# Moving the token transposes and the router of a mixture-of-experts block to another PSUM bank, with one exponential over two banks and a step order for each engine

**Profile.** The page is one execution under the profiler, slowest core; times in us unless marked ns, Lnnn a source line. Parts: engine busy times, 40 slices in busy tenths (PEclk is TensorE's granted clock), DMA queues, the critical chain, the costliest instruction groups (busy, mean ns, idle before and its releaser), DMA issues. The chain is left out here.

```text
span 234.6 us, 4879 instructions
## 1 busy us (share of the span) xinstructions
PE 206.7 (88%) x1678; PEld 146.5 (62%) x1678; DVE 139.5 (59%) x453; ACT 139.3 (59%) x300; POOL 104.9 (45%) x272
## 2 busy tenths in 40 slices
PE   7788686898889899799998988899969899989697
PEld 2554434446656577677786766578738667667374
DVE  1348675555566686697656586767574565364331
ACT  2555647787866775585859866768945343522131
POOL 3455795654765644636354364255431252041100
PEclk9799979999999999999999999999999999999999
DMA  2669100000000000000000000000000000000000
GB/s 46 133 111 189 35 0 0 4 0 0 3 0 3 0 4 0 1 27 0 3 22 1 3 0 4 22 0 3 1 22 3 22 4 0 22 0 4 22 1 22
DMA packets 12625, 4.34 MB, mean 19 GB/s; under 512 B 6276, under 2 KB 12472, under 8 KB 12600
## 3 DMA queue, kind: packets, MB, share of 16 engines
q1 hardware_dynamic: 12104, 3.94, 8.3%
q10 hardware_dynamic: 496, 0.09, 0.2%
HBM read 2.98 MB, written 1.05 MB: 17 GB/s over the span
## 5 line engine op out<-in xcount | busy, mean ns | idle before, releaser
L756 ACT ACTIVATE EB_<-sc_ps 128x512 f32<-128x512 f32 x64 | 34.7, 595 | 17.0 <-PE sc_ps L546 16.9
L664 PE MATMUL hidden_ps<-XTT,keys_sb 128*128 128x256 f32 x128 | 34.3, 391 | 1.0 <-ACT HR L794 0.9
L649 PE MATMUL moe_ps<-val_sb,HWT 128*128 128x128 f32 x256 | 34.4, 277 | 0.8 <-DVE HWT L1077 0.7
L649 PEld LDWEIGHTS moe_ps<-val_sb,HWT 128*128 128x128 f32 x256 | 31.1, 191 | 2.4 <-DVE HWT L1077 1.7
L1077 DVE TENSOR_TENSOR HWT<-hidden_ps,HR 128x512 f32<-128x512 f32 x32 | 22.0, 688 | 17.5 <-ACT HR L794 8.6
L794 ACT ACTIVATE HR<-hidden_ps 128x512 f32<-128x512 f32 x32 | 19.1, 597 | 22.0 <-PE hidden_ps L664 22.0
L546 PE MATMUL sc_ps<-HLT 32*128 32x256 f16 x256 | 19.7, 271 | 7.9 <-ACT EB_ L756 5.1
L425 PE MATMUL hidden_ps<-idle_sb 128*128 128x512 bf16 x86 | 24.6, 412 | 1.2 <-DVE idle_sb L837 1.2
L664 PEld LDWEIGHTS hidden_ps<-XTT,keys_sb 128*128 128x128 f32 x128 | 21.8, 190 | 5.5 <-ACT HR L794 2.0
L546 PEld LDWEIGHTS sc_ps<-HLT 32*128 32x128 f16 x256 | 10.4, 93 | 16.8 <-issue 11.4
L560 PE MATMUL attn_ps<-EB_,PA 128*32 128x256 f32 x256 | 18.0, 401 | 1.2 <-ACT EB_ L756 1.2
(11 more groups left out here) (201 smaller groups left out, 426.5 us busy)
## 6 DMA issues: line engine op xcount, KB each, us to landing
X<-in_x SPq DMA_DIRECT2D x8, 128.0 KB, 7.7
out<-OB SPq DMA_DIRECT2D x8, 128.0 KB, 1.8
keys_sb<-in_L_ffn_keys SPq DMA_DIRECT2D x1, 512.0 KB, 7.9
val_sb<-in_L_ffn_values SPq DMA_DIRECT2D x1, 512.0 KB, 9.5
w_sb<-in_L_attn_W SPq DMA_DIRECT2D x1, 256.0 KB, 2.6
...
```

The source lines that it names most:

```text
L649: last = mm(moe_ps[:, t * C:(t + 1) * C], HWT[:, k % 4, t * P:(t + 1) * P], val_sb[:, k, :], start=(k == 0 and t == 0), stop=(k == EB - 1) ...
L664: last = mm(hidden_ps[0][:, i * N:(i + 1) * N], keys_sb[:, k * EPB:(k + 1) * EPB, :].rearrange("p e h -> p (e h)"), XTT[:, b % 2, :], star ...
L756: fn(EB_[:, h, :, :].rearrange("p t n -> p (t n)"), sc_ps[i][:, :], ACT.Exp, scale=1.0 / math.sqrt(DK)).then_inc(s_prob, 1)
```

**Timings so far.**

| what | value |
|---|---|
| time, median of 2 runs | 238.0 us (237.91 to 238.09) |
| profiled execution, its own time | 236.44 us |
| its span, first to last instruction | 234.6 us |
| mean granted clock of TensorE in it | 0.985 |
| TensorE busy | 206.7 us, 88% of the span |
| VectorE, ScalarE, GpSimd busy | 139.5, 139.3, 104.9 us |

**Reference program.**

```python
# 1 convolutional self-attention over the 256 tokens of an image
f, g, h = x @ Wf + bf, x @ Wg + bg, x @ Wh + bh          # 16 wide
t = gamma * (softmax(f @ g.T) @ h) @ Wv + bv + x
# 2 attention on cos, 8 heads of 16; y = layernorm(t)
c = cos(y + theta); p = cumprod(c); p[..., 0] = prod(c[..., 1:])
attn = softmax(p @ p.T / sqrt(16)) @ p                   # per head
x1 = layernorm(y + attn @ W_comb.T + b_comb) * g1 + be1
# 3 feed-forward on 8 channels, 512 hidden
q = cos(x1[..., :8]) * cos(phi)
t = t + layernorm(x1 + relu(q @ W1.T + b1) @ W2.T + b2) * g2 + be2
# 4 mixture of 32 experts of 32, the two best of a token
u = layernorm(t); s = sigmoid(u @ expert_sel.T); w = top2(s)
out = t + einsum(relu(u @ keys), w, values)
```

**Modification.** The changed kernel makes the two score banks one tile of two banks, and one exponential of 1024 columns reads both heads of a pair, where two of 512 did. Its semaphore counts pairs, not heads. The token transposes and the router's scores are written to `ffn_ps`, where `moe_ps` was. So `moe_transpose` has no wait for the sum of the batch before; `moe_spread`, now the first to write `moe_ps`, has it; and `ffn_transpose` of batch b waits for the router's exponential of batch b-1, where it waited for that batch's feed-forward sum. ORDER has a part of its own for each of the four engines. The layernorms stay on VectorE, with their roots on GpSimd. Number and kind of the matmuls and of the fillers are the same; seven filler steps stand behind the last `moe_output`, where there were four.

In TensorE's new order the tail reads: `attn_context1` of batch 7, `moe_spread` and `moe_pair0` of 4, `attn_turn` 7, `moe_pair1` 4, `attn_back` and `attn_combine` 7, a filler, `moe_transpose` 5, `moe_pair2` 4, `moe_select` 5, a filler, `ffn_transpose` 6, `moe_pair3` 4, `ffn_hidden0` 6, a filler, `ffn_hidden1` 6, `moe_output` 4, `ffn_output` 6, a filler, `moe_spread` 5 and its first three pairs, `moe_transpose` 6, `moe_pair3` 5, `moe_select` 6, a filler, `ffn_transpose` and `ffn_hidden0` 7, a filler, `ffn_hidden1` 7, `moe_output` 5, `ffn_output` 7, `moe_spread` and `moe_pair0` 6, two fillers, two pairs, a filler, `moe_transpose` and `moe_select` 7, `moe_pair3` 6, a filler, `moe_output` 6, a filler, and then batch 7's experts.

```diff
--- before.py
+++ after.py
@@ -26,47 +26,105 @@
 
 
 ORDER = {
...
-    "conv_output": (17, 37, 50, 84, 112, 151, 190, 239),
...
-    "attn_transpose": (36, 58, 92, 139, 177, 213, 246, 278),
-    "attn_pair0": (39, 59, 93, 142, 180, 218, 247, 282),
...
-    "attn_context1": (52, 83, 122, 163, 201, 238, 263, 300),
...
-    "ffn_norm": (70, 99, 152, 192, 226, 253, 279, 314),
...
-    "ffn_cos": (77, 115, 161, 204, 234, 267, 289, 325),
-    "ffn_transpose": (87, 126, 167, 210, 240, 274, 294, 334),
...
-    "ffn_output": (103, 159, 188, 224, 269, 290, 321, 345),
-    "norm_second": (104, 160, 189, 248, 283, 295, 322, 346),
-    "norm_third": (111, 169, 198, 250, 288, 305, 331, 350),
-    "moe_transpose": (121, 178, 212, 261, 296, 318, 338, 355),
-    "moe_select": (128, 183, 215, 264, 298, 319, 339, 356),
-    "moe_topk": (140, 184, 221, 265, 299, 320, 340, 357),
-    "moe_spread": (148, 191, 227, 272, 306, 327, 347, 362),
...
-    "moe_pair3": (173, 205, 252, 286, 312, 333, 352, 366),
-    "moe_output": (176, 209, 257, 293, 313, 335, 353, 367),
...
-    "warm_late": (301, 302, 317, 323, 324, 326, 329, 337, 342, 343, 344, 354, 358, 359, 360, 361, 368, 369, 370, 371),
+    "tensor": {
...
+        "conv_turn": (15, 24, 42, 61, 88, 113, 143, 188),
+        "conv_output": (18, 25, 58, 67, 91, 115, 150, 192),
+        "attn_transpose": (32, 52, 75, 112, 137, 159, 183, 206),
+        "attn_pair0": (33, 53, 79, 114, 140, 164, 185, 208),
...
+        "attn_context1": (48, 68, 96, 128, 154, 178, 197, 222),
...
+        "ffn_transpose": (72, 105, 135, 163, 196, 216, 234, 250),
+        "ffn_hidden0": (74, 110, 139, 166, 198, 218, 236, 251),
...
+        "ffn_output": (87, 123, 145, 181, 207, 221, 240, 255),
+        "moe_transpose": (98, 130, 155, 191, 213, 230, 246, 263),
+        "moe_select": (102, 133, 160, 194, 214, 232, 248, 264),
+        "moe_spread": (119, 148, 172, 201, 223, 242, 256, 269),
...
+        "moe_pair2": (127, 153, 179, 209, 231, 245, 261, 273),
+        "moe_pair3": (129, 157, 186, 211, 235, 247, 265, 274),
+        "moe_output": (136, 165, 195, 217, 239, 254, 267, 276),
...
+        "warm_late": (229, 233, 237, 241, 249, 252, 258, 259, 262, 266, 268, 271, 275, 277, 278, 279, 280, 281, 282, 283),
+    },
+    "scalar": {
...
+        "conv_scores": (4, 8, 16, 28, 45, 59, 82, 117),
...
+        "proj_cos": (11, 19, 34, 52, 70, 95, 118, 140),
...
+        "attn_pair0": (14, 25, 41, 62, 85, 106, 124, 146),
+        "attn_pair1": (15, 27, 44, 64, 87, 109, 126, 148),
...
+        "ffn_transpose": (37, 57, 81, 105, 133, 152, 167, 177),
...
+        "ffn_norm": (26, 42, 63, 89, 110, 128, 144, 162),
+        "ffn_cos": (33, 49, 73, 101, 120, 136, 145, 166),
+        "moe_transpose": (53, 78, 102, 130, 150, 164, 175, 185),
+        "moe_select": (55, 79, 103, 132, 151, 165, 176, 186),
...
+        "moe_pair2": (75, 96, 122, 147, 163, 174, 184, 191),
+        "moe_pair3": (76, 100, 125, 149, 168, 178, 187, 192),
+    },
+    "vector": {
...
+        "conv_output": (7, 13, 31, 40, 54, 69, 100, 136),
...
+        "proj_reduce": (11, 21, 36, 49, 71, 93, 123, 144),
...
+        "ffn_output": (51, 76, 95, 128, 153, 161, 175, 185),
+        "ffn_norm": (32, 50, 72, 97, 117, 134, 151, 169),
...
+        "norm_second": (53, 78, 96, 130, 154, 162, 176, 186),
+        "norm_third": (56, 80, 102, 132, 156, 165, 179, 189),
+        "moe_select": (61, 91, 111, 138, 159, 172, 182, 191),
+        "moe_pair0": (74, 98, 119, 146, 163, 177, 187, 195),
...
+        "moe_pair3": (82, 107, 133, 157, 171, 181, 192, 198),
...
+        "moe_topk": (67, 94, 112, 140, 160, 173, 183, 193),
+    },
+    "gpsimd": {
...
+        "proj_norm": (4, 8, 16, 21, 32, 41, 52, 60),
...
+        "attn_pair0": (9,),
+        "ffn_norm": (15, 23, 33, 45, 51, 59, 65, 72),
...
+        "norm_second": (24, 34, 44, 57, 66, 70, 74, 78),
+        "norm_third": (25, 37, 46, 58, 67, 71, 76, 79),
+        "moe_topk": (31, 43, 50, 61, 68, 73, 77, 80),
+    },
 }
 
 
@@ -357,7 +415,8 @@
 
         conv_ps = ps("conv_ps")
         attn_ps = ps("attn_ps")
-        sc_ps = [ps("sc0_ps"), ps("sc1_ps")]
+        both_ps = es.enter_context(nc.psum_tensor("sc_ps", [P, 4 * N], F32))
+        sc_ps = [both_ps[:, 0:2 * N], both_ps[:, 2 * N:4 * N]]
         ffn_ps = ps("ffn_ps")
         hidden_ps = [ps("hidden0_ps"), ps("hidden1_ps")]
         moe_ps = ps("moe_ps")
@@ -407,8 +466,8 @@
         W2_LOADED = 16 * 10
         W3_LOADED = 16 * 2
 
-        def run_steps(steps):
-            for _, b, name in sorted((at, b, name) for name, row in ORDER.items() for b, at in enumerate(row)):
+        def run_steps(engine, steps):
+            for _, b, name in sorted((at, b, name) for name, row in ORDER[engine].items() for b, at in enumerate(row)):
                 step = name.rstrip("0123456789")
                 if name in steps:
                     steps[name](b)
@@ -517,7 +576,7 @@
                 if b == 0:
                     pe.wait_ge(s_rc, 1)
                 if b:
-                    pe.wait_ge(s_prob, H * b)
+                    pe.wait_ge(s_prob, H // 2 * b)
                 pe.wait_ge(s_hi, b + 1)
                 pe.wait_ge(s_lo, b + 1)
                 for side in range(2):
@@ -535,8 +594,8 @@
                 pe.wait_ge(s_HLT, b + 1)
                 if b == 0 and p == 0:
                     pe.wait_ge(s_b1, 1)
-                n = H * b + 2 * p
-                if n >= 2:
+                n = H // 2 * b + p
+                if n:
                     pe.wait_ge(s_prob, n)
                 for t in range(TB):
                     for side in range(2):
@@ -549,7 +608,7 @@
                                 last.then_inc(s_score_ps, 1)
 
             def attn_context(b, g):
-                pe.wait_ge(s_prob, H * b + 4 * g + 4)
+                pe.wait_ge(s_prob, H // 2 * b + 2 * g + 2)
                 if g == 0 and b == 0:
                     pe.wait_ge(s_wcT, 1)
                 if g == 0 and b:
@@ -589,7 +648,7 @@
                 if b == 0:
                     pe.wait_ge(s_w2T, 1)
                 if b:
-                    pe.wait_ge(s_z2, b)
+                    pe.wait_ge(s_sel_e, b)
                 pe.wait_ge(s_q_l, b + 1)
                 for t in range(TB):
                     last = tr(b16(ffn_ps)[0:QK, t * P:(t + 1) * P], QS[:, b, t, :], identb[:, :])
@@ -617,17 +676,15 @@
             def moe_transpose(b):
                 if b == 0:
                     pe.wait_ge(s_selT, 1)
-                if b:
-                    pe.wait_ge(s_out_sb, b)
                 pe.wait_ge(s_xt, b + 1)
                 for t in range(TB):
-                    last = tr(moe_ps[:, t * P:(t + 1) * P], XTK[:, b % 2, t, :], ident[:, :])
+                    last = tr(ffn_ps[:, t * P:(t + 1) * P], XTK[:, b % 2, t, :], ident[:, :])
                 last.then_inc(s_xtT_ps, 1)
 
             def moe_select(b):
                 pe.wait_ge(s_xtT, b + 1)
                 for t in range(TB):
-                    last = mm(moe_ps[:, t * E:(t + 1) * E], XTT[:, b % 2, t * P:(t + 1) * P], selT_sb[:, :],
+                    last = mm(ffn_ps[:, t * E:(t + 1) * E], XTT[:, b % 2, t * P:(t + 1) * P], selT_sb[:, :],
                               start=True, stop=True)
                 last.then_inc(s_sel_ps, 1)
 
@@ -635,7 +692,9 @@
                 pe.wait_ge(s_w_l, b + 1)
                 if b == 0:
                     pe.wait_ge(s_zeroed, 1)
-                pe.wait_ge(s_sel_e, b + 1)
+                    pe.wait_ge(s_w1T, 1)
+                else:
+                    pe.wait_ge(s_out_sb, b)
                 for t in range(TB):
                     last = tr(b16(moe_ps, F16)[0:3 * E, t * P:(t + 1) * P], WP[:, b, t].rearrange("p i e -> p (i e)"), identh[:, :])
                 last.then_inc(s_wT_ps, 1)
@@ -677,7 +736,7 @@
             def moe_output(b):
                 moe_out(b, 3)
 
-            run_steps({
+            run_steps("tensor", {
                 "warm_early": warm_early, "warm_late": warm_late,
                 "conv_transpose": conv_transpose, "conv_project": conv_project, "conv_stack": conv_stack,
                 "conv_scores": conv_scores, "conv_turn": conv_turn, "conv_output": conv_output,
@@ -748,13 +807,11 @@
                      PA[:, b % 2, :, :, 0:DK].rearrange("p t h d -> p (t h) d")).then_inc(s_hi, 1)
 
             def attn_pair(b, p):
-                for i in range(2):
-                    h = 2 * p + i
-                    act.wait_ge(s_score_ps, H * b + h + 1)
-                    if b >= 1:
-                        act.wait_ge(s_ctx_ps, 2 * (b - 1) + h // 4 + 1)
-                    fn(EB_[:, h, :, :].rearrange("p t n -> p (t n)"), sc_ps[i][:, :], ACT.Exp,
-                       scale=1.0 / math.sqrt(DK)).then_inc(s_prob, 1)
+                act.wait_ge(s_score_ps, H * b + 2 * p + 2)
+                if b >= 1:
+                    act.wait_ge(s_ctx_ps, 2 * (b - 1) + p // 2 + 1)
```

(12 more changed lines are left out.)

53 lines of the change are left out of this document (36 added, 17 removed), and 20 rows, old and new, of the table ORDER.

**Effect.** Run time went down by 3.3%.

| | before | after |
|---|---|---|
| time, median of the runs | 238.0 us (10 runs, 235.32 to 239.61) | 229.06 us (11 runs, 228.85 to 230.88) |
| profiled execution, its own time | 236.44 us | 228.91 us |
| its span | 234.6 us | 227.1 us |
| mean granted clock of TensorE in it | 0.985 | 1.00 |

The ratio is 0.9666, with a 95% interval of 0.9627 to 0.9704: the change makes the kernel 3.3% faster. The forecast was 231.8 us. Where it was 1.00 all through, the kernel before took 234.92 to 235.56 us (nine executions of forty, median 235.18) and the changed one 228.85 to 229.90 (nine of twelve, median 228.96). That is 6.2 us between equals.

A forecast was written before the change was run, and what follows sets the result against it. TensorE's in-order queue bounds the kernel (busy 206.7 of 234.6 us), so only idle time can be won: -2.2 + 0 - 4.3 + 0.3 = -6.2, from 238.0 to 231.8 us; own range 229 to 234.5 (0.50), 8 in 10 from 228 to 237.5.

The forecast's parts named there:

- the dip: TensorE at half speed in 32 to 34 us, after a thinly busy stretch; its going was put at some 1.5 us.
- Head: Up to the token transposes of attention batch 3: new queue orders start them earlier, -2.2 us, bounds 0 and -3.6.
- my walk leaves similar holes there, so I take the end with the dip: Early TensorE queue, orders walked to 75.8 to 76.6 us: half-speed stretch assumed to stay, so -2.2 of -2.9 to -2.1.
- The exponential: One 1024-wide exponential per pair on ScalarE: 1.05 us for 1.08, matmul started 0.07 later; net 0, bounds -1 and +3.
- Middle: From attention 3's transposes to batch 7's last attention context: about as many short gaps as now, 0, bounds -3 and +4.
- Tail: Last context to last expert product, three stations (router select of 5, feed-forward output of 7, last product): -4.3, bounds -2.5 and -5.0.
- much of it comes from one queue: Tail: batch 7's sum is ready at 179.25, its squares start at 183.72 behind four expert Relus; the new order puts them ahead.
- The price of the longer hold of the bank: Second tail station, batch 5's router select to batch 7's feed-forward output, feed-forward bank held through norms and router: 22.1 for 18.7 us.
- End: Behind the last expert product: fourteen fillers, 3.02 us, instead of 2.7 for sum, store and close: +0.3.
- A: Rival: early lead spent in the matmul-bound middle, only the last station's -2.75 + 0.3 stays; 235.5 us, chance 0.30.
- B: Rival: feed-forward bank becomes the loop, TensorE's transposes wait for the previous batch's router; slower, 245 us, chance 0.10.
- C: Rival: half-speed stretch goes through shorter early holes (1.5 us), middle loses half its idle time (3.0); 227.3 us, chance 0.10.

**Why the prediction was right where it was, and where it missed.**

The sign held, and the range by little (229.06, its low end 229). The sum (-6.2) is what the two kernels differ by at equal clock (235.18 to 228.96), but that agreement is luck in part: without the dip the head gave some 0.7 us in the spans, not 2.2, and the middle and the tail gave 0.94 and 0.5 us more than their terms.

- **Head, -2.2 forecast, -2.28 in the spans: right number, half right reason.** From the first token transposes it is 49.51 against 52.06, so -2.55; the changed kernel starts them 0.27 later. Of this 1.6 is the dip that did not come (52.06 to 50.44), and 0.9 the orders and the exponential (50.44 to 49.51). Two misses met. My walk without the dip came to 75.8, and the transposes stand at 76.44: 0.6 us too hopeful of the queues. And the step "my walk leaves similar holes there, so I take the end with the dip" failed: such holes are there (1.22 of 2.00 us busy from 26 us, 1.48 from 30 us), and the clock held. Why it held is not shown. The walk's spread gave the dip 0.8 us; it costs 1.6. That the early squares unblock VectorE is shown (1.1 us of queue when put late again).
- **The exponential, 0 on the path: nearly right.** The duration (1.05) was near 1.024. A merged pair ends 0.03 us earlier behind its scores than the old form did, where the prediction set 0.03 saved against 0.07 lost. TensorE waits for single exponentials in places (0.26 us at 34.93, 0.30 at 165.83 in the changed kernel), so it counts there: 0.9 us at most, some 0.4 by the estimate above.
- **Middle, 0 forecast, -0.94.** Of it at most 0.3 is the exponential (0.90 - 0.58); where the rest comes from is open.
- **Tail, -4.3 forecast, -4.83.** By its stations: 9.7 us for 10.2, 22.2 for 22.1, 22.6 for 22.5 (to 179.09, 201.27 and 223.85). The first station shortens by 5.5 us, and in it the wait for the shared bank ahead of batch 5's token transposes is gone (8 us before, 0.10 now). That the router of 7 beside the experts of 6 is worth the last station is shown: undone, 3.8 us come back, 2.8 without the stretch at half speed. The step "much of it comes from one queue" failed: late squares cost 3.2 us in the changed kernel, through VectorE's queue ahead of batch 6's sum, but in the kernel before that sum was not held (0.17 us behind its product) and batch 7's cosines waited 5.7 us for TensorE. The two undone give 7.0 us together, more than the tail won: the prices do not add.
- **The price of the longer hold of the bank, +3.4 in the second station: right** (22.2 for 18.7, +3.5). One bank more, with an order that uses it, gives 3.7 back at the last product.
- **End, +0.3 forecast, +0.55**: all of it goes when the end fillers go (2.76 us for 2.7).
- **The rivals.** A did not come: the middle kept the lead and added to it. (Its -2.75 should be -2.85, 22.5 for 25.35, by the walk's own figures.) B did not come: the feed-forward transposes of 6 and 7 start at 179.40 and 196.21 with no wait recorded, a filler between them and the select, and the middle idles 5.1 us. C came by half: the dip went (its 1.5 us are 1.6), though not shown to go by its reason of shorter holes, and the middle did not halve its idle time (6.3 to 5.1). The forecast stood on the median of 238.0, 2.8 us above the kernel before at clock 1.00, and let the changed kernel lose as much to the clock. It loses 0.1 (229.06 to 228.96): that is the 2.7 us by which the median lies below the forecast.
- **The table switch.** The rows show the sine 0.02 us behind the load, before and after. The Trainium skill (ScalarE: Activation LUTs, What ACT_TABLE_LOAD costs) puts a drain on each switch, by which the time would have been 234.6 by the prediction's estimate; the trace does not show the drain, and the measured time does not either.
